# Phases by integer doubling, channel sum on VectorE, fp32 scores in row groups and mixes in row halves

### What is the reference?

```
# 1. tokens: for channel row h, mode n and step l (1024 steps), complex arithmetic
dt  = exp(log_dt);  A = -exp(inv_A_real) + 1j * A_imag
K   = 2 * einsum('chn,hnl->chl', B * C * (exp(A*dt) - 1) / A, exp(A*dt * l)).real   # C is x
# 2. attention, 32 heads in 8 groups of 4, head width 32
h   = K + softmax(causal(q k^T) / sqrt(32)) v @ Wo + bo      # q, k, v from layernorm(K)
# 3. router: top 8 of 64 experts
w   = top_k(softmax(layernorm(h) @ router.T + router_bias), 8)
out = h + layernorm(h) * sum(w) + w_dense @ expert_bias
```

### What does the change do?

- The turns are int32, a whole turn being 2^32. VectorE multiplies the first fraction by 2^32 once, and GpSimd fills the other 63 steps by six additions of doubling width (1, 2, 4, ... 32) for the first 16 pairs and six more for the other 48. ScalarE's Abs and Sin read the integers. `fraction` goes.
- The sum of the channels (`c_sum`) and the decay exponents go from GpSimd to VectorE, the sum between the exponents and the work on the coefficients' tables. Chunks 2 to 7 get their decays by two wide exponentials (before: chunks 3 to 5 by one).
- VectorE copies one half of the last chunk's positions in place of ScalarE.
- Scores: queries and keys stay as plain fp32 in the layout of the projection. Each unit of 4 tiles is 4 fp32 products of 32 rows, one per row group of TensorE, and 4 fp32r products of one row which add the shift. The restacking DMAs go; one DMA for each half of the heads lays the maxima in the four row groups. The low parts of queries and keys, and the keys' stacked copies and their transposes, go.
- The first unit's scores stand ahead of the last projection, and 14 of the 16 row tiles within or after the projections (before: 10).
- The mix is two products of 64 rows in two row halves; the row that held 65 goes to ScalarE as a bias.

```diff
+TURN_GROUPS = [(0, 2 * PJ), (2 * PJ, NJ)]
+DOUBLINGS = 6
+DEC_EARLY, DEC_MID, DEC_BATCH = 2, 4, 8
...
+            def place_shift(gg):
+
                 sp.wait_ge(shift_ready, gg + 1)
-                sp.dma_start(q_stack[gg][SHIFT_ROW:KROWS, :, :, :].bitcast(F32), shift[gg][:, :].bitcast(F32))\
-                  .then_inc(shift_stacked[gg], 16)
-
-            sp.wait_ge(kv_raw, KVB)
-            sp.wait_ge(squares_summed, KVB)
-            for gg in range(GG):
-                if gg == 0:
-                    for n in range(KD + SLOTS, KD + SLOTS + 2):
-                        load_weight(n)
-                sp.wait_ge(query_high, REP * (gg + 1))
-                stack_queries(nc.sync, query_high_stacked, gg, 0, q_high[gg])
-                stack_queries(nc.sync, query_high_stacked, gg, 2, q_high[gg])
-                sp.wait_ge(query_low, REP * (gg + 1))
-                stack_queries(nc.sync, query_low_stacked, gg, 1, q_low[gg])
-                if gg == 0:
-                    for n in range(KD + SLOTS + 2, NW):
-                        load_weight(n)
-                    stack_shift(0)
-            stack_shift(1)
-            sp.wait_ge(shift_stacked[GG - 1], 16)
+                sp.dma_start(shift_rows[0:(GJ - 1) * HD + 1:HD, gg, :, :].bitcast(F32), shift[gg][:, :].bitcast(F32))\
+                  .then_inc(shift_placed[gg], 16)
+
+            for n in range(KD + SLOTS, NW - 1):
+                load_weight(n)
+            place_shift(0)
+            load_weight(NW - 1)
+            place_shift(1)
...
-            def turn_part(n):
-                js = slice(n * PJ, (n + 1) * PJ)
-                g.tensor_tensor(cos_t[:, js, PH_FIRST:NPH], bcast(sm["u"][:, js], 2, NRUN),
-                                bcast(steps[:, PH_FIRST:NPH], 1, PJ), ALU.mult).then_inc(turns_ready, 1)
-
-            def exponents(c):
-                j0, k = CHUNKS[c]
-                js = slice(j0, j0 + k)
-                g.tensor_tensor(dec[:, js, :], bcast(sm["ar"][:, js], 2, L1),
-                                bcast(steps[:, NPH:NPH + L1], 1, k), ALU.mult).then_inc(exponents_ready, 1)
+            def double_turns(n):
+
+                js = slice(*TURN_GROUPS[n])
+                for level in range(DOUBLINGS):
+                    w = 2 ** level
+                    g.tensor_tensor(turns[:, js, w:2 * w], turns[:, js, 0:w], bcast(turns[:, js, w - 1], 2, w), ALU.add)                     .then_inc(turns_ready, 1)
+                    if level < DOUBLINGS - 1:
+                        pool.wait_ge(turns_ready, n * DOUBLINGS + level + 1)
 
             def powers(c):
...
-            pool.wait_ge(steps_ready, 1)
-            pool.wait_ge(u_ready, 1)
-            pool.wait_ge(angle_ready, 1)
-            for n in range(PHASE_PARTS):
-                turn_part(n)
-            pool.wait_ge(b_c_loaded, 32)
-            g.tensor_tensor(c_sum[:, :, :], c_all[:, 0, :, :], c_all[:, 1, :, :], ALU.add).then_inc(channels_summed, 1)
-            for c in range(DEC_EARLY, DEC_BATCH):
-                exponents(c)
+            pool.wait_ge(turns_begun, 1)
+            for n in range(len(TURN_GROUPS)):
+                double_turns(n)
             for c in range(NCH):
...
-            def phases(n, angle, js, cols):
-                act.wait_ge(angle_ready, n + 1)
-                a.activation(cos_t[:, js, cols], angle, ACT.Abs).then_inc(trig_ready, 1)
-                a.activation(sin_t[:, js, cols], angle, ACT.Sin, scale=-TURN_IN).then_inc(trig_ready, 1)
+            def phases(n, angle, cos, sin, turn):
+                a.activation(cos, angle, ACT.Abs).then_inc(trig_ready, 1)
+                a.activation(sin, angle, ACT.Sin, scale=-TURN_IN / turn).then_inc(trig_ready, 1)
                 act.wait_ge(trig_ready, 3 * n + 1)
-                a.activation(cos_t[:, js, cols], cos_t[:, js, cols], ACT.Sin, bias=half_pi[:, 0:1], scale=-TURN_IN)\
-                 .then_inc(trig_ready, 1)
+                a.activation(cos, cos, ACT.Sin, bias=half_pi[:, 0:1], scale=-TURN_IN / turn).then_inc(trig_ready, 1)
 
             def phase_part(n):
-                phases(n + 1, frac[n % FRAC_BUFS][:, :, :], slice(n * PJ, (n + 1) * PJ), slice(PH_FIRST, NPH))
+                js = slice(n * PJ, (n + 1) * PJ)
+                act.wait_ge(turns_ready, DOUBLINGS * (1 if n < 2 else 2))
+                phases(n + 1, turns[:, js, :], cos_t[:, js, PH_ONE:NPH], sin_t[:, js, PH_ONE:NPH], TURN)
...
+            for n in range(3):
+                phase_part(n)
+                negate_sines(n)
+            decays_at_once(DEC_EARLY, DEC_MID)
+            decays_at_once(DEC_MID, DEC_BATCH)
+            phase_part(3)
+            negate_sines(3)
+            negate_sines(4)
...
+            def keep_query(t):
+                act.wait_ge(query_summed, t + 1)
+                a.activation(q_kept[t // REP][:, :, t % REP, :],
+                             bank[PROJ_BANKS[t]][:, 0:NT].rearrange("p (b t) -> p b t", b=NB), ACT.Copy).then_inc(query_kept, 1)
+
+            def exponentials(i, j):
+                if i >= 2 and j == 0:
+                    act.wait_ge(context_summed, i - 1)
+                act.wait_ge(scores_ready, i * GJ + j + 1)
+                a.activation(p_t[i % 2][:, j, :], bank[UNIT_BANKS[i][j]][:, :], ACT.Exp, scale=SCALE).then_inc(probs_ready, 1)
 
             for t in range(NPJ):
-                act.wait_ge(query_summed, t + 1)
-                a.activation(q_high[t // REP][:, :, t % REP, :],
-                             bank[4 + t % 4][:, 0:NT].rearrange("p (b t) -> p b t", b=NB), ACT.Copy).then_inc(query_high, 1)
-                if t < REP:
-                    weight_high(KD + t)
-                elif t > REP:
-                    weight_high(KD + t - 1)
                 if t == REP - 1:
-                    for n in range(len(UNITS) - 1):
-                        stacked_keys(n)
-                elif t == REP:
-                    stacked_keys(len(UNITS) - 1)
+                    act.wait_ge(keys_turned, len(UNITS))
+                    a.activation(k_kept[:, :, :, :], bank[TURN_BANK][:, :].rearrange("p (b g t) -> p b g t", b=NB, g=GG),
+                                 ACT.Copy).then_inc(keys_kept, 1)
+                keep_query(t)
+                weight_high(KD + t)
+                if t == NPJ - 2:
+                    for j in range(GJ):
+                        exponentials(0, j)
...
+            ts(turns[:, :, 0], frac_first[:, :, PH_ONE], TURN, None, ALU.mult).then_inc(turns_begun, 1)
+
+            def exponents(c):
+                j0, k = CHUNKS[c]
+                js = slice(j0, j0 + k)
+                tt(dec[:, js, :], bcast(rate[:, js], 2, L1), bcast(steps[:, PH_FIRST:PH_FIRST + L1], 1, k), ALU.mult)\
+                    .then_inc(exponents_ready, 1)
...
-            for n in range(1, 5):
-                fraction(n)
-            dve.wait_ge(half_sine_ready, 2)
+            for c in range(DEC_EARLY, DEC_BATCH):
+                exponents(c)
+            dve.wait_ge(c_loaded, 16)
+            tt(c_sum[:, :, :], c_all[:, 0, :, :], c_all[:, 1, :, :], ALU.add).then_inc(channels_summed, 1)
...
-            for n in range(5, PHASE_PARTS):
-                fraction(n)
-                dve.wait_ge(angle_ready, n + 2)
-                coefficients(n - 4)
-            for c in range(4, NCH):
+            for c in range(NCH):
...
-            def queries_low(t):
-                tt(q_low[t // REP][:, :, t % REP, :], bank[4 + t % 4][:, 0:NT].rearrange("p (b t) -> p b t", b=NB),
-                   q_high[t // REP][:, :, t % REP, :].bitcast(F32), ALU.subtract).then_inc(query_low, 1)
-
-            def copy_bf(t):
-                queries_bf(t)
-                queries_low(t)
-
-            copy_bf(0)
+            def round_query(t):
+                dve.wait_ge(query_kept, t + 1)
+                v.tensor_copy(q_bf[:, :, t // REP, t % REP, :],
+                              bank[PROJ_BANKS[t]][:, 0:NT].rearrange("p (b t) -> p b t", b=NB)).then_inc(query_rounded, 1)
+
+            round_query(0)
...
+            invert(0)
+            normalise(0)
+            maximum(14)
+            context_low(0)
+            maximum(15)
+            invert(1)
+            shifts(1)
+            normalise(1)
+            context_low(1)
+            for h in range(2, 2 * len(UNITS), 2):
                 invert(h)
-                if h:
-                    context_low(h - 1)
                 normalise(h)
-            context_low(2 * len(UNITS) - 1)
+                invert(h + 1)
+                context_low(h)
+                normalise(h + 1)
+                context_low(h + 1)
...
+            def scores(i):
+
+                b, gg = UNITS[i]
+                if i == 0:
+                    pe.wait_ge(ones_rounded, 1)
+                    pe.wait_ge(keys_kept, 1)
+                    pe.wait_ge(query_rounded, NPJ - 1)
+                elif i == 1:
+                    pe.wait_ge(probs_ready, 2)
+                    pe.wait_ge(query_rounded, NPJ)
```

(167 more changed lines are left out.)

346 lines of the change are left out of this document (143 added, 203 removed).

### Where does the old version spend its time?

One profiled execution on the slowest core, in us unless ns is written; L12 is line 12 of the kernel. 1 busy time (PEld: TensorE's weight loads), 2 busy tenths in 40 slices (PEclk: granted clock), 3 DMA queues, 4 the chain that ended last, 5 costly groups with the idle time before them and its releaser, 6 DMA issues.

```text
span 172.8 us, 3287 instructions; the slowest of 8 cores (168.5 to 172.8 us)
## 1 busy us (share of the span) xinstructions
PE 139.5 (81%) x1200; PEld 115.6 (67%) x1200; DVE 135.7 (78%) x275; ACT 105.9 (61%) x213; POOL 110.8 (64%) x109
## 2 busy tenths in 40 slices
PE   0075007966899979999999999989789999999982
PEld 0074007966899979999999988843156667888720
DVE  4899989999999927887977799986863669358582
ACT  5999997979998448879983444169052310021540
POOL 5499999999999802988599975508960295010100
PEclk9999555999999999999999999999956999999985
DMA  5997000000000000266535499948371000000014
GB/s 65 286 279 228 0 4 2 4 0 4 0 4 0 4 0 4 69 205 217 145 128 212 142 226 209 260 106 206 82 192 59 0 4 0 0 0 0 2 77 166
DMA packets 8831, 15.50 MB, mean 90 GB/s; under 512 B 3056, under 2 KB 4400, under 8 KB 8816
## 3 DMA queue, kind: packets, MB, share of 16 engines
q1 hardware_dynamic: 8816, 15.31, 32.0%
HBM read 11.08 MB, written 1.05 MB: 70 GB/s over the span
## 4 chain that ended last, share of the span: by engine, by line
PE 58%; ACT 9%; DVE 9%; SPq 4%; issue 3%; DMA 2%; DVEq 0%; ACTq 0%
PE bank L1217 8%; PE bank L1177 6%; PE bank L1357 5%; PE bank L1358 5%; PE bank L1359 5%; PE bank L1233 5%; PE bank L1234 4%; PE bank L1235 4%; SPq L373 4%; ACT dec L598 4%; ACT x_t L607 2%; PE bank L1376 2%; PE bank L1386 2%; DMA q_stack<-shift 2%; PE bank L1314 2%
## 5 line engine op out<-in xcount | busy, mean ns | idle before, releaser
L392 POOL TENSOR_TENSOR w_lo<-raw,w_hi 128x1024 fp32r<-128x1024 f32 x16 | 37.8, 2382 | 7.8 <-ACT w_hi L647 7.8
L1177 PE MATMUL bank<-g_re,e_re 64*128 64x128 f32 (+1 forms) x256 | 28.3, 286 | 15.6 <-DVE g_im L870 11.9
L1177 PEld LDWEIGHTS bank<-g_re,e_re 64*128 64x128 f32 x256 | 22.3, 196 | 16.7 <-issue 12.6
L1177 PE MATMUL bank<-g_im,e_im 64*128 64x128 f32 (+1 forms) x256 | 27.6, 279 | 0.0
L1177 PEld LDWEIGHTS bank<-g_im,e_im 64*128 64x128 f32 x256 | 22.3, 196 | 0.0
L1233 PE MATMUL bank<-xt_hi,w_hi 128*128 128x256 f32 x64 | 19.2, 301 | 0.0
L529 POOL TENSOR_SCALAR_AFFINE_SELECT p_t<-p_t 128x1024 f32<-128x1024 f32 x8 | 8.7, 1092 | 15.0 <-ACT p_t L728 14.9
L1234 PE MATMUL bank<-xt_lo,w_hi 128*128 128x256 f32 x64 | 18.1, 282 | 0.0
L1235 PE MATMUL bank<-xt_hi,w_lo 128*128 128x256 f32 x64 | 18.1, 282 | 0.0
L728 ACT ACTIVATE p_t<-bank 128x512 f32<-128x512 f32 x16 | 9.3, 597 | 12.2 <-PE bank L1314 11.8
L647 ACT ACTIVATE w_hi<-raw 128x1024 fp32r<-128x1024 f32 x16 | 16.6, 1051 | 0.0
(11 more groups left out here) (189 smaller groups left out, 368.7 us busy)
## 6 DMA issues: line engine op xcount, KB each, us to landing
raw<-w_q SPq DMA_DIRECT2D x8, 512.0 KB, 5.3
raw<-w_out SPq DMA_DIRECT2D x8, 512.0 KB, 3.7
q_stack<-q_hi SPq DMA_DIRECT2D x16, 128.0 KB, 3.1
q_stack<-q_lo SPq DMA_DIRECT2D x8, 128.0 KB, 3.5
out<-h SPq DMA_DIRECT2D x4, 256.0 KB, 2.1
c_all<-c_in SPq DMA_DIRECT2D x1, 640.0 KB, 5.8
wkv<-w_kv SPq DMA_DIRECT2D x1, 512.0 KB, 7.5
bo_all<-bo SPq DMA_DIRECT2D x1, 512.0 KB, 4.1
```

Of the source, the lines that this page charges most:

```text
L392: ops.tensor_tensor(w_lo[:, n % KD, :], raw[n % SLOTS][:, :], w_hi[:, n % KD, :].bitcast(F32), ALU.subtract)\
L1177: ins = mm(bank[u * 2 + h][:, cols], e1[c % E1_BUFS][rows, i, :], gt[u][rows, cols], start=first, stop=not first, skip_group_check=True)
```

### What were the times without the change?

| | |
|---|---|
| timed, three runs | 175.81, 188.73 and 190.81 us (median 188.73) |
| the profiled execution | 174.66 us, span 172.8 us on the slowest core |
| spans of the eight cores | 168.5 to 172.8 us |
| TensorE busy | 139.5 us (81%) |
| VectorE busy | 135.7 us (78%) |
| ScalarE busy | 105.9 us (61%) |
| GpSimd busy | 110.8 us (64%) |
| chain that ended last | PE 58%, ACT 9%, DVE 9%, SPq 4%, issue 3%, DMA 2% |

### Faster or slower?

Run time went down by 5.0%.

The changed kernel took 167.17 us (median of five runs, 166.73 to 176.66) against 188.53 us before (175.47 to 190.81 on the same chip). The levels are 166.7 to 167.2 us and 175.5 to 175.8 us, and the ratio is 0.950 (95% interval 0.946 to 0.954), which is 8.8 us. The profiled execution took 167.17 us, with a span of 165.1 us on its slowest core, against 174.66 and 172.8 us before.

The account below looks back on a forecast made before the run. The prediction took GpSimd to bound the set-up and a sync-queue chain the attention; 4, 7 and 1 us (mix) make 12 off 175.8: 164 us. Chances: over 2% faster 0.87, within 2% 0.08, over 2% slower 0.05; the range's limits are not given.

Parts of the forecast that it names:

- GpSimd bounds it and both engines reach the last chunk earlier: Set-up: GpSimd works without pause from 37 to 53 us; relieved, it and VectorE reach the last chunk 4 us earlier, TensorE following.
- about 7 us: Set-up, VectorE: work gained from six exponent products and the channels' sum, against eight fractions of about 1.4 us lost.
- The attention, forecast 7 us: Attention: bound by a chain through the sync queue; without restacking DMAs the output projection ends near 153 us instead of 160.
- 38 us of products: Attention: TensorE has some 38 us of products left from 114 us on, so the output projection ends near 153 us.
- the strongest way to the other side: Scores and set-up: fp32 products run one after another, integer additions take twice as long; 10 and 8 us back, 181 us.
- 1.5 us more, 1.7 less: Ahead of the last projection: row tiles and first unit cost TensorE about 1.5 us, dropped key transposes save 1.7.
- The forecast's own 1.3 us for a unit: Attention scores: a unit with fp32 products side by side should take about 1.3 us against 0.9.
- The chain of waits: Attention, sync queue: restacking DMAs, then the maxima's, let the third unit start only at 124.5 us, 11 us after the projections.
- The mix, forecast 1 us: Last mix: two products taking 3.2 us take about 1.6 side by side, of which 1 us reaches the end.
- The integer additions, forecast 9.5 us: Set-up, GpSimd: additions over as many elements replace phase products of 8.0 us, with 1.5 us allowed for twelve dependent steps.

### Why was the prediction partly right?

**The main cause.** The change made the kernel 8.8 us faster (167 against 175.7 us). The larger part lies in the attention. The scores no longer need queries restacked by DMAs, so TensorE no longer waits for maxima queued behind those DMAs, and the first unit and the row tiles could move ahead of the last projection: with all 24 restacking DMAs put back into the changed kernel it took 172.7 us, 5.8 us more. The smaller part is the set-up: the new set-up alone, in the kernel before, took about 172.7 us, some 3 us less. That the two come to about 9 us is partly luck, for they are not clean shares. The 5.8 us were measured in the new order (3 to 7.6 us by the intervals of the ratios), and its trace shows 3.3 us at most, core for core; the mix is in neither.

**The set-up, forecast 4 us by "GpSimd bounds it and both engines reach the last chunk earlier".** Right on six of eight cores, where the first projection starts 3.5 to 4.6 us earlier core for core. On core 0, at full clock, the mode sums end 3.3 us and the projections start 3.5 us earlier. With the channels' sum given back to GpSimd, TensorE's first mode sum started 1.0 us earlier on that core, and the last one 1.1 us later, together with GpSimd's last products. The step failed on the slowest core, where 1.3 us were left (core 6 itself gained 2.0 us; core 7, the slowest before, had its first projection 0.7 us ahead of core 6). The forecast counted the channels' sum on VectorE by its length alone, inside "about 7 us". It stands beside GpSimd's widest addition, of 2.75 us. On cores 5 and 6 VectorE got there about 1 us later, having waited 1.3 to 1.5 us for the landing of the channels, met that addition, and its sum took 2.6 and 2.8 us instead of 0.8 to 1.1. The first mode sum started at 28.9 us on core 6, against 26.0 us on core 0, and even GpSimd then waited 2.2 us for TensorE to free a buffer. With the sum moved behind the coefficients' tables, on the same engine, the slowest span in the profile fell from 165.1 to 162.9 us and the spread between cores from 3.0 to 1.1 us; the times fell by 0.3 to 2.2 us, which is not clear of noise. A program of eight cores ends with its slowest, so a collision on two of them is its price.

The Trainium skill, page "SBUF — State Buffer", section "Who interferes with whom", says that a VectorE instruction with two inputs in SBUF contends with a GpSimd instruction that reads SBUF, that the port pair they share is an exclusive lock, and that the order of issue decides who blocks. The trace agrees: issued within the addition, on core 6, the sum ended about 0.7 us after it; issued just ahead of it, on core 0, the sum took 0.82 us and the addition 3.2 us instead of 2.75. The exponents, which take their rate from PSUM, took 0.94 us each beside the same additions.

**The attention, forecast 7 us.** On the slowest core 5.4 us came; on core 0, at full clock throughout, only 2.6 us (4.8 us less behind the projections, 2.2 us more in them). The part behind the last projection was sized right for the slowest core: 38 us of products and an end 39 us after it were forecast, and 39.0 us measured. Products of 32 rows did run side by side in the four row groups (four fp32 ones in 1.14 us), so the strongest way to the other side, that they run one after another, did not come about (its price of 10 and 8 us on top of 164 us comes to 182 us, not 181). The term that was mis-sized is the stretch of the projections: no net change was forecast (1.5 us more, 1.7 less), and 2.2 us more were measured at full clock. The forecast's own 1.3 us for a unit left 0.2 us of the 1.5 for four more row tiles; in the trace these (0.43 us each) and the first unit (1.3 us) come to 3.0 us. The sixteen transposes of stacked keys that went had 1.75 us; the remaining 1 us lies in short waits of TensorE, such as the 0.3 us before the first unit for the seventh query's rounding, and was not resolved further. The chain of waits gave the sync queue 11 us. Of that TensorE had really been idle for about 2 us in 122 to 126 us. What the DMAs cost in the new order was shown by putting them back: the second half's alone left the ratio to the kernel before at 0.947 (0.950 without them) and TensorE waited 0.3 to 1.5 us for them; both halves cost 5.8 us. In the trace of the latter the first maxima hold up the last projection: the stretch of the projections is 3.5 us longer on one core and 0.2 to 1.3 us on five others. The rest of the 5.8 us stays open.

**The clock.** Part of the attention's gain on the slowest core is clock, for which the forecast had no term. Before, core 7 and core 0 had similar waits between 122 and 126 us; core 7 then ran at 0.50 until 130 us, core 0 at 1.00, and the stretch behind the projections took 46.6 us on the one and 43.8 us on the other. The kernel before, windows of core 7, then of core 0:

```profile
122.00:126.00 4.00, 2.25 (x15) 0.61 (x7) 2.52 (x3) 0.90 (x2) 3.93 (x2) 1.00 0.21 54
126.00:130.00 4.00, 3.87 (x9) 2.57 (x9) 3.40 (x6) 1.85 (x5) 2.18 (x2) 0.50 0.72 185
```

```profile
122.00:126.00 4.00, 1.99 (x8) 0.67 (x4) 1.69 (x3) 1.52 (x4) 3.41 (x3) 1.00 0.39 92
126.00:130.00 4.00, 3.57 (x19) 2.60 (x21) 4.00 (x6) 1.80 (x4) 1.82 (x2) 1.00 0.65 166
```

The changed kernel, core 6:

```profile
122.00:126.00 4.00, 4.00 (x33) 1.82 (x26) 3.39 (x4) 0.99 (x3) 1.56 (x1) 1.00 0.50 127
126.00:130.00 4.00, 3.35 (x24) 1.86 (x27) 1.67 (x4) 2.04 (x5) 2.19 (x2) 1.00 0.66 147
```

TensorE is busy throughout 122 to 126 us on this core, and no core of the changed kernel's profile falls from full clock between 114 and 150 us.

**The mix, forecast 1 us.** From the last output product to the end the slowest core took 12.2 instead of 13.2 us, so the figure came, but in part by the clock. The forecast took its 3.2 us for the last pair of products from core 7, which then ran at a clock of 0.50 to 0.74; on core 0 the pair fell from 1.98 to 1.13 us and that stretch from 12.1 to 11.8 us. The integer additions, forecast 9.5 us with their dependent steps, took 9.7 to 10.2 us.

**The sum.** 12 us were forecast and 8.8 came. In the profiles of the two slowest cores 7.7 us came: 2.7 us short in the set-up, 1.6 us in the attention. The other 1.1 us of the 8.8 are differences between the profiled executions and the times.

### What carries over to other kernels?

When a step moves from GpSimd to VectorE, look at what GpSimd runs beside it and where the operands lie: an instruction with both inputs in SBUF that meets a long GpSimd instruction pays the rest of that instruction, as the channels' sum did here (2.6 to 2.8 us instead of 0.8 to 1.1), and whether it meets it can differ from core to core and from one execution to the next. Read the trace of more than the slowest core before a forecast: the core at full clock separates what the work costs from what the clock adds. What a removed DMA chain is worth depends on the work that TensorE has beside it: the chain of waits gave it 11 us here, while TensorE had been idle for about 2 us of them.

### What did the hardware show that was not expected?

- The channels' sum, 128 x 640 fp32 with both inputs in SBUF, took 0.81 to 3.38 us on VectorE over all profiles, by where it fell beside GpSimd's addition of 128 x 1536 integers; behind the tables, beside products of 0.95 us, it took 1.0 to 1.65 us.
- The same waits cost some cores their clock and others not: after 1.75 us of idle time within 122 to 126 us the clock of core 7 was 0.50 in the next 4 us, that of core 0 stayed at 1.00 after 2.0 us. With all the restacking DMAs put back, 1.7 us of idle time were followed by 3 us at half clock on one core, while another kept 1.00.
- Integer additions of GpSimd cost little more than its fp32 products: 4,032 elements in twelve dependent steps took 9.7 us, eight fp32 products of 504 elements 8.0 us. The widest addition alone, 1,536 elements, took 2.75 us, which is less for each element than a product of 504 (1.04 us). The page "GPSIMD Engine Reference" of the Trainium skill, section "Engine selection", calls such an addition with 32-bit integers exact and wrapping, which the phases rely on; no run here tests another type.
